# Experts' bias products inside the last attention pass, GpSimd's clearing away from the normalisations, and routing products on 32 rows

## The chip, the cores and the metric

One core of a Trainium2 chip runs the whole program in one launch. The metric is the time on the device in microseconds (us), a median of several runs. TensorE multiplies, VectorE and ScalarE work on its results, GpSimd (POOL in the profile) adds and clears buffers in SBUF, and SyncE issues the loads.

## The reference

A token array x of 4 x 256 tokens by 128 features goes through four layers. Each layer adds two gated sublayers, an attention over a context of the same size and a feed-forward block, each fed with x after a layer normalisation:

```
x = x + tanh(g_xattn[l]) * attention_l(layernorm(x), ctx)
x = x + tanh(g_ffn[l])   * feed_forward_l(x)
```

- Layer 0: 16 heads of width 8 with softmax; then two branches of 8 low-rank products with a cumulative sum over the tokens, weighted by a softmax router over 8 experts ("feed-forward 0").
- Layer 1: 16 heads of width 64 with squared ReLU scores under a mask ("attention 1"); then 8 experts with a layer normalisation of their own and a hard argmax choice ("the experts"): `h = (x - mu) * rsqrt(var) * gamma + beta`, `relu(h W1 + b1) W2 + b2`.
- Layer 2: narrow attention without weights, then one product with weights rounded to 4 bits.
- Layer 3: 16 heads of width 64 with clipped softmax ("attention 3"); then 8 gated experts of which two count for each token, and a shared one ("the mixture").

Everything is float32.

## The kernel before

Every engine has its own stream of instructions, written out by hand, and they meet at semaphores only. The activations stay in SBUF, transposed (features on 128 partitions, 1024 tokens along them) for the products and token by token for the normalisations. To keep float32 exact at the speed of a one-pass product, operands are split in a high and a low part and multiplied three times (`mm3`, lines 180 to 182).

A normalisation n (0 to 9) runs so: VectorE computes mean and variance (L220 to L225); GpSimd raises the variance to the power -1/2 (`norm_pool`, L241) while VectorE does something else (`meanwhile`: splitting the next weights); VectorE refines it (L230 to L233) and writes eight normalised tiles (L236); TensorE transposes each (`norm_pe`, L247) into banks 6 and 7; ScalarE copies them out (L256 to L260), and VectorE makes the low part (L270).

The work around the change, in the order of the program:

- **Clearing.** `small_pool` (L491, L493) clears two buffers of the narrow attention; it stands right behind the power of normalisation 0. `clear_pool` (L1130, L1132) stands behind the powers of normalisations 1, 3 and 9. It clears the accumulator `out_t` of the feed-forward block that follows, all 128 rows of the routing weights (`f_wt`, `g_wt`, `k_wt`) and, for the first two blocks, the router's stack `stk`; for feed-forward 0 it also sets the ones of the cumulative sum.
- **Attention 1 and 3** (`wide_pe` and its partners) go over four passes of four heads. A pass has eight steps g: the value product (L691), the scores of step g + 2 (L678), and in turn the projections of the next pass, the denominators (L704), the spread of their reciprocals (L711) and the output product (L719). In the last pass the projections of a next pass fall away.
- **Bias products** (`f1_shifts_pe`, L1242): the experts' beta goes through W1 in 32 products of one column. A float32 product counts as two instructions, so the trace has 64. They stand on TensorE between attention 1 and the transposes of normalisation 3. VectorE copies the 32 columns out of bank 4 (L1356) after that normalisation, before it forms the first biases.
- **Routing products** spread each expert's weight for a token over 128 partitions: a selection matrix times the transposed router stack. Only the first 32 rows of either hold anything (`stack_act` writes 32 rows), but all 128 are multiplied. They stand between three-product groups in feed-forward 0 (L1078: 4 passes x 4), in the experts (L1278: 8 pairs) and in the mixture (L1495: 8 pairs); L1099 is the same for the bias of feed-forward 0.

The loads are issued ahead by SyncE. That of the experts' weights is issued at 227.22 us and takes 12.2 us to land, so it is there before attention 1, whose first products start at 245.45 us.

## Time and profile before

| | |
|---|---|
| median of 3 runs | 1056.24 us (1052.09 to 1058.91) |
| the profiled execution's own time | 1057.06 us |
| its span in the trace | 1055.3 us |
| TensorE busy | 851.2 us (81% of the span) |
| VectorE busy | 757.6 us (72%) |
| ScalarE busy | 448.0 us (42%) |
| GpSimd busy | 164.3 us (16%) |

Times in the trace are from the start of the span. Engines are PE (TensorE; PEld is its weight load), DVE (VectorE), ACT (ScalarE), POOL (GpSimd). A line of a timeline gives start, duration, engine, source line, operation, output and input, the count, and in brackets the idle time ahead of it and the instruction that ended it. The duration of a product overlaps that of the next one, so the spacing of starts is what it costs.

### The profile page before, as it was taken

The page shows a single profiled execution, that of the slowest core. Times are in us where ns is not written, and L with a number is a line of the kernel's source. Part 1 is how long each engine was busy: PE and PEld are TensorE (multiplying, and loading weights), DVE is VectorE, ACT ScalarE, POOL GpSimd, SP SyncE. Part 2 cuts the span into 40 slices and gives each one's busy share as a digit, 9 for nine tenths or more (in the row PEclk, how much of TensorE's full clock was granted, in tenths as well). Part 3 has the DMA queues.
Part 4 walks back from the last instruction along what each step waited for, and adds up shares of the span by engine and source line. Part 5 has one row for each costly group of instructions (what it writes and reads, how often), then busy time and mean ns, then how long its engine had stood idle before and what let it go on. Part 6 is the DMA issues. An engine that isn't in the chain of part 4 may idle for free. (4 is left out here: it accounts for less than half of the span.)

```text
span 1055.3 us, 14982 instructions
## 1 busy us (share of the span) xinstructions
PE 851.2 (81%) x5078; PEld 611.0 (58%) x5078; DVE 757.6 (72%) x1388; ACT 448.0 (42%) x661; POOL 164.3 (16%) x131
## 2 busy tenths in 40 slices
PE   2688746875898898899966888558989957999996
PEld 2555435544565566777744655345666635777774
DVE  4688664766867767478876788667677674878785
ACT  2245413212444442189941544224434413555553
POOL 1000010001323222112230000113232230011112
PEclk9699966998999899599985999869999986999999
DMA  8000000030000000000020032000000000000000
GB/s 331 1 1 0 1 0 1 0 144 16 2 0 0 0 1 2 0 1 0 1 80 0 1 127 127 1 1 1 1 0 0 1 1 0 1 0 0 0 1 21
DMA packets 1915, 22.77 MB, mean 22 GB/s; under 512 B 208, under 2 KB 208, under 8 KB 1104
## 3 DMA queue, kind: packets, MB, share of 16 engines
q1 hardware_dynamic: 1872, 22.22, 5.2%
q8 instruction: 25, 0.41, 0.2%
q14 instruction: 18, 0.15, 0.0%
HBM read 21.69 MB, written 0.52 MB: 21 GB/s over the span
## 5 line engine op out<-in xcount | busy, mean ns | idle before, releaser
L180 PE MATMUL banks<-normed_t_high,work_split 128*128 128x512 f32 x260 | 116.5, 448 | 49.1 <-DVE normed_tokens L917 15.5
L851 POOL TENSOR_TENSOR work<-work 128x512 f32<-128x512 f32 x64 | 85.9, 1343 | 234.8 <-PE banks L704 146.5
L182 PE MATMUL banks<-normed_t_high,work_split 128*128 128x512 f32 x260 | 107.5, 414 | 0.0
L181 PE MATMUL banks<-normed_t_low,work_split 128*128 128x512 f32 x260 | 107.4, 413 | 0.0
L524 DVE TENSOR_REDUCE work<-banks 128x2 f32<-128x512 f32 x128 | 84.9, 687 | 27.0 <-PE banks L359 26.6
L180 PEld LDWEIGHTS banks<-normed_t_high,work_split 128*128 128x128 f32 x260 | 51.5, 198 | 73.4 <-issue 31.8
L471 ACT ACTIVATE work<-banks 128x1024 f32<-128x1024 f32 x64 | 65.3, 1024 | 47.7 <-PE banks L374 47.7
L180 PE MATMUL banks<-work_split 128*128 128x512 f32 x164 | 73.9, 451 | 12.7 <-DVE work_split L1179 6.8
L241 POOL TENSOR_TENSOR ln_rstd<-ln_var_eps,minus_half 128x8 f32<-128x8 f32 x10 | 17.9, 1789 | 392.6 <-DVE ln_var_eps L225 392.6
L1631 DVE TENSOR_TENSOR work<-work,banks 128x512 f32<-128x512 f32 x68 | 46.6, 687 | 38.8 <-ACT work L1520 38.4
L691 PE MATMUL banks<-work 128*64 128x256 f32 x512 | 70.6, 397 | 4.2 <-ACT work L811 4.2
L1520 ACT ACTIVATE work<-banks 128x512 f32<-128x512 f32 x68 | 40.6, 598 | 73.9 <-PE banks L182 73.9
L359 PE MATMUL banks<-work_split 128*128 128x256 f32 x256 | 60.7, 338 | 13.1 <-DVE work L524 10.2
L181 PE MATMUL banks<-work_split 128*128 128x512 f32 x164 | 66.6, 406 | 0.0
L182 PE MATMUL banks<-work_split 128*128 128x512 f32 x164 | 66.6, 406 | 0.0
L1379 DVE TENSOR_TENSOR work_split<-work,work_split 128x512 fp32r<-128x512 f32 x64 | 51.1, 799 | 21.4 <-ACT work_split L1306 21.1
L359 PEld LDWEIGHTS banks<-work_split 128*128 128x128 f32 x256 | 43.1, 211 | 36.2 <-DVE work L524 25.2
L678 PEld LDWEIGHTS banks<-work_split 64*128 64x128 f32 x768 | 49.4, 185 | 24.3 <-issue 23.9
L678 PE MATMUL banks<-work_split 64*128 64x256 f32 x768 | 62.1, 295 | 0.0
L182 PEld LDWEIGHTS banks<-normed_t_high,work_split 128*128 128x128 f32 x260 | 52.0, 200 | 12.8
L181 PEld LDWEIGHTS banks<-normed_t_low,work_split 128*128 128x128 f32 x260 | 52.1, 201 | 10.3 <-issue 1.2
L180 PEld LDWEIGHTS banks<-work_split 128*128 128x128 f32 x164 | 32.3, 197 | 41.9 <-DVE work_split L1594 17.1
(229 smaller groups left out, 1828.0 us busy)
## 6 DMA issues: line engine op xcount, KB each, us to landing
raw_b<-in_wf SPq DMA_DIRECT2D x1, 6528.0 KB, 19.4
raw_a<-in_wf SPq DMA_DIRECT2D x1, 4096.0 KB, 12.2
raw_a<-in_wf SPq DMA_DIRECT2D x1, 2048.0 KB, 13.2
raw_b<-in_wb SPq DMA_DIRECT2D x1, 2048.0 KB, 17.6
raw_a<-in_wb SPq DMA_DIRECT2D x1, 2048.0 KB, 7.8
small_operands<-in_small SPq DMA_DIRECT2D x1, 1600.0 KB, 7.2
residual<-in_x SPq DMA_DIRECT2D x1, 512.0 KB, 3.8
sublayer_out_t<-in_ctx_t SPq DMA_DIRECT2D x1, 512.0 KB, 8.0
```

The source lines that it names most:

```text
L180: nc.tensor.matmul(o, w[0], m[0], start=start, stop=False)
L181: nc.tensor.matmul(o, w[0], m[1], start=False, stop=False)
L182: return nc.tensor.matmul(o, w[1], m[0], start=False, stop=stop)
L359: last = nc.tensor.matmul(ps[:, 6 + n % 2, (j % 2) * S:(j % 2 + 1) * S], a_y[:, t * P:(t + 1) * P], a_km[j][:, (t // 2) * S:(t // 2 + 1) * S],
L471: nc.scalar.activation(a_p[u % 2], bank(2 * (u % 2), 2), ACT.Exp, scale=float(1.0 / np.sqrt(np.float32(DH8)))).then_inc(A["p"].sem, 1)
L524: nc.vector.tensor_reduce(a_nm[:, t, j0:j0 + 2], bank(6 + n % 2).rearrange("p (j k) -> p j k", j=2), AX.X, ALU.max, negate=True).then_inc( ...
L678: last = nc.tensor.matmul(ps[:, 2 * (g % 2) + h, kb * S:(kb + 1) * S], w_k[kt][rows, keys], w_q[qt][rows, b * S:(b + 1) * S], start=n == 0 ...
L691: last = nc.tensor.matmul(ps[DH * h:DH * (h + 1), 4, (b % 2) * S:(b % 2 + 1) * S], w_v[:, 2 * b + kb, (2 * p + h) * DH:(2 * p + h + 1) * D ...
L851: nc.gpsimd.tensor_tensor(w_ps[g % 2].rearrange("p (h q) -> p h q", h=2), v[:, :, 0, :], v[:, :, 1, :], ALU.add).then_inc(W["ps"].sem, 1)
L1379: nc.vector.tensor_tensor(g_a[n % 4][1], g_af[n % 4], g_a[n % 4][0].bitcast(F32), ALU.subtract)\
L1520: nc.scalar.activation(k_sg[n % 2], bank(n % 2), ACT.Silu).then_inc(K["sg"].sem, 1)
L1631: nc.vector.tensor_tensor(k_af[n % 2], k_sg[n % 2], bank(2 + n % 2), ALU.mult).then_inc(K["a"].sem, 1)
```

## The change

1. `f1_shifts_pe` is cut in four parts of two experts (8 products, 16 instructions each). They stand at the end of steps 4, 5, 6 and 7 of the last pass of attention 1, and write bank 7 instead of bank 4. VectorE copies the result out in `f1_first`, in the `meanwhile` of normalisation 3, ahead of the split of the first weights.
2. `small_pool(0)` goes ahead of the power of normalisation 0. `clear_pool` clears `out_t` alone: for feed-forward 0 before normalisation 1, as soon as the context that was loaded there has been used; for the two later blocks after GpSimd's first two additions of attention 1 and attention 3 (`between`). The ones are set apart, at another place of the work buffer, before that.
3. The routing weights and the stack are no longer cleared. The routing products read 32 rows of both operands instead.

```
-            for e in range(E):
+            for e in (2 * part, 2 * part + 1):
                 for f in range(NF):
-                    last = nc.tensor.matmul(ps[:, 4, e * NF + f:e * NF + f + 1],
+                    last = nc.tensor.matmul(ps[:, 7, e * NF + f:e * NF + f + 1],
...
                         if k >= 1:
                             output(i, k - 1)
+                    if beside is not None and not ahead and g >= 4:
+                        if g == 4:
+                            at(i, "el", 8)
+                        beside(g - 4)
...
         def f1_first(dve):
             dve.wait_ge(ld["f1"], 16)
+            dve.wait_ge(s_gb, 4)
+            nc.vector.tensor_copy(g_shift, ps[:, 7, 0:E * NF]).then_inc(s_gs, 1)
...
-                nc.tensor.matmul(bank(4 + h), f_sel[br], half(f_wt, h), start=True, stop=True)\
+                nc.tensor.matmul(bank(4 + h), f_sel[br][0:BLK, :], half(f_wt, h)[0:BLK, :], start=True, stop=True)\
...
-                            last = nc.tensor.matmul(bank(5 + h), g_sel[s], half(g_wt, h), start=True, stop=True)
+                            last = nc.tensor.matmul(bank(5 + h), g_sel[s][0:BLK, :], half(g_wt, h)[0:BLK, :], start=True, stop=True)
...
-                            last = nc.tensor.matmul(bank(6 + h), k_sel[s], half(k_wt, h), start=True, stop=True)
+                            last = nc.tensor.matmul(bank(6 + h), k_sel[s][0:BLK, :], half(k_wt, h)[0:BLK, :], start=True, stop=True)
...
-        def clear_pool(pool, n, t, *values):
-            for v, x in values:
-                nc.gpsimd.memset(v, x).then_inc(s_pcl, 1)
-            pool.wait_ge(s_pcl, t)
+        def clear_pool(pool, n):
             nc.gpsimd.memset(out_t[:, :], 0.0).then_inc(s_clear, 1)
             pool.wait_ge(s_clear, n + 1)
...
-            norm_pool(pool, 0)
             small_pool(pool, 0)
+            norm_pool(pool, 0)
             quant_pool(pool)
+            ones_pool(pool)
+            pool.wait_ge(s_va, 1)
+            pool.wait_ge(s_ctx, 1)
+            clear_pool(pool, 0)
             norm_pool(pool, 1)
-            clear_pool(pool, 0, 3, (f_ones, 1.0), (f_wt.bitcast(F32), 0.0), (stk, 0.0))
             norm_pool(pool, 2)
             wide_pool_init(pool, 0, 2)
-            wide_pool(pool, 0)
+            wide_pool(pool, 0, lambda: clear_pool(pool, 1))
             norm_pool(pool, 3)
-            clear_pool(pool, 1, 5, (g_wt.bitcast(F32), 0.0), (stk, 0.0))
```

Attention 3 and normalisation 9 change on GpSimd in the same way. VectorE's waits for the clearing ahead of the router stack of the experts and of the mixture are dropped.

## Rows read from the trace of the kernel before

**Rows 1.** Windows, inside the experts and the mixture; busy us by engine.

```profile
456.00:479.50 23.50, 23.42 (x100) 18.24 (x99) 19.82 (x30) 21.82 (x35) 6.30 (x4) 1.00 0.00 1
...
906.00:943.00 37.00, 36.23 (x150) 27.11 (x149) 29.63 (x47) 19.71 (x34) 5.11 (x5) 1.00 0.00 0
```

**Rows 2.** Timeline, TensorE, end of attention 1 and normalisation 3: start, us, instruction.

```profile
417.64 2.08 PE L719 MATMUL banks<-raw_b,work 128*128 128x128 f32 x8 [0.78 <-DVE work L910]
...
419.51 13.65 PE L1242 MATMUL banks<-small_operands,raw_a 128*128 128x1 f32 x64
...
433.02 1.95 PE L247 MATMUL banks<-small_operands,normed_tokens 128*128 128x128 f32 x8
```

**Rows 3.** Timeline, VectorE, the same stretch.

```profile
419.75 0.69 DVE L917 TENSOR_TENSOR normed_tokens<-normed_tokens,banks 128x512 f32<-128x512 f32 x1 [2.17 <-PE banks L719]
...
427.13 2.65 DVE L236 TENSOR_SCALAR normed_tokens<-residual,ln_mean_var,ln_rstd 128x128 f32<-128x128 f32 x8
...
439.89 0.23 DVE L1361 COPY router<-banks 128x64 f32<-128x64 f32 x1 [2.52 <-PE banks L1005]
```

**Rows 4.** Timeline, VectorE, normalisation 9, where no bias products stand.

```profile
870.67 2.14 DVE L236 TENSOR_SCALAR normed_tokens<-residual,ln_mean_var,ln_rstd 128x128 f32<-128x128 f32 x8
...
878.17 0.22 DVE L1575 COPY router<-banks 128x64 f32<-128x64 f32 x1 [2.95 <-PE banks L1005]
```

**Rows 5.** Source L236, normalisations 0, 1, 2, 9: ns min/median/max, first, last start.

```profile
L236 DVE TENSOR_SCALAR normed_tokens<-residual,ln_mean_var,ln_rstd x8: 328/332/1237, 13.6 to 16.1; 128x128 f32<-128x128 f32 x8
...
L236 DVE TENSOR_SCALAR normed_tokens<-residual,ln_mean_var,ln_rstd x8: 328/462/1047, 142.1 to 144.7; 128x128 f32<-128x128 f32 x8
...
L236 DVE TENSOR_SCALAR normed_tokens<-residual,ln_mean_var,ln_rstd x8: 340/342/347, 246.5 to 248.3; 128x128 f32<-128x128 f32 x8
...
L236 DVE TENSOR_SCALAR normed_tokens<-residual,ln_mean_var,ln_rstd x8: 328/335/544, 870.7 to 872.5; 128x128 f32<-128x128 f32 x8
```

**Rows 6.** Timeline, GpSimd, clearing beside normalisations 0 and 1.

```profile
12.96 1.83 POOL L491 MEMSET work<- 128x1024 f32 x2
...
142.90 0.98 POOL L1132 MEMSET sublayer_out_t<- 128x1024 f32 x1
```

**Rows 7.** Timeline, TensorE, last pass of attention 1.

```profile
410.14 1.13 PE L711 MATMUL banks<-work,small_operands 128*128 128x256 f32 x4 [0.82 <-DVE work L903]
...
415.73 1.13 PE L711 MATMUL banks<-work,small_operands 128*128 128x256 f32 x4 [1.79 <-DVE normed_tokens L917]
```

**Rows 8.** Timeline, VectorE, last pass of attention 1.

```profile
415.05 0.63 DVE L917 TENSOR_TENSOR normed_tokens<-normed_tokens,banks 128x512 f32<-128x512 f32 x1
```

**Rows 9.** Timeline, TensorE, sixteen loads of 128x128 at the full clock.

```profile
238.40 2.05 PE L285 MATMUL banks<-small_operands,sublayer_out_t 128*128 128x128 f32 x16 [1.38 <-DVE sublayer_out_t L1216]
```

**Rows 10.** Windows, end of attention 1; the granted clock follows POOL.

```profile
417.00:420.00 3.00, 2.36 (x11) 2.36 (x12) 0.83 (x2) 0.00 (x0) 0.00 (x0) 0.53 0.02 5
```

**Rows 11.** Timeline, TensorE, between tile shapes (rows*columns) in attention 1.

```profile
388.74 0.98 PE L678 MATMUL banks<-work_split 64*128 64x256 f32 x12
...
389.64 0.50 PE L180 MATMUL banks<-normed_t_high,work_split 128*128 128x512 f32 x1
...
389.98 0.40 PE L181 MATMUL banks<-normed_t_low,work_split 128*128 128x512 f32 x1
...
390.91 0.40 PE L182 MATMUL banks<-context_t_high,work_split 128*128 128x512 f32 x1
...
391.23 1.08 PE L691 MATMUL banks<-work 128*64 128x256 f32 x8
```

**Rows 12.** Timeline, TensorE, the routing products of feed-forward 0 and the experts.

```profile
204.18 0.39 PE L1078 MATMUL banks<-work_split 128*128 128x512 f32 x1
...
206.95 0.50 PE L180 MATMUL banks<-work_split 128*128 128x512 f32 x1 [1.52 <-DVE work_split L1179]
...
488.13 0.63 PE L1278 MATMUL banks<-work_split 128*128 128x512 f32 x2
```

**Rows 13.** Timeline, VectorE, waiting for the routing product of feed-forward 0.

```profile
204.68 0.69 DVE L1186 TENSOR_TENSOR work<-work,banks 128x512 f32<-128x512 f32 x1 [0.46 <-PE banks L1078]
```

More of the change, by code:

```diff
@@ L649, in wide_first_values_pe, with wide_pe @@
                 wide_values(n, n)
-        def wide_pe(pe, c, m, raw, r0):
+        def wide_pe(pe, c, m, raw, r0, beside=None):
             def at(i, name, k):
@@ L843, in wide_pool_init, with wide_pool @@
             pool.wait_ge(s_winit, c + 1)
-        def wide_pool(pool, c):
+        def wide_pool(pool, c, between):
             def add(i, g):
@@ L859, in wide_pool @@
             add(0, 1)
+            between()
             wide_passes(pool, body)
@@ L1031, in build @@
         f_u = [wf[:, 3072 + 128 * k:3200 + 128 * k] for k in range(2)]
-        f_ones = wf[:, 3328:3584]
+        f_ones = wf[:, 6208:6464]
         f_h = [wf[:, 4096 + 1024 * k:5120 + 1024 * k] for k in range(2)]
@@ L1098, in f0_pe @@
             for h in range(2):
-                last = nc.tensor.matmul(bank(6 + h), col("b_experts"), half(f_wt, h).bitcast(F32), start=True, stop=True)
+                last = nc.tensor.matmul(bank(6 + h), col("b_experts")[0:BLK, :], half(f_wt, h)[0:BLK, :].bitcast(F32),
+                                        start=True, stop=True)
             last.then_inc(s_fb, 1)
@@ L1125, in f0_weights, with ones_pool @@
             order.done(nc.vector.tensor_tensor(f_w[1], col("W_Q", 0, 4 * P), f_w[0].bitcast(F32), ALU.subtract))
-        def clear_pool(pool, n, t, *values):
-            for v, x in values:
-                nc.gpsimd.memset(v, x).then_inc(s_pcl, 1)
-            pool.wait_ge(s_pcl, t)
+        def clear_pool(pool, n):
             nc.gpsimd.memset(out_t[:, :], 0.0).then_inc(s_clear, 1)
             pool.wait_ge(s_clear, n + 1)
+        def ones_pool(pool):
+            nc.gpsimd.memset(f_ones, 1.0).then_inc(s_pcl, 1)
         def f0_dve(dve, order):
+            dve.wait_ge(s_pcl, 1)
             dve.wait_ge(s_clear, 1)
@@ L1219, in build @@
         G = signals("f1", E // 2, w=10, up=16, a=16, al=16, dn=16, cb=2, cc=2, t=4, acc=4)
-        s_gb = sem("f1_bias_product")
+        s_gb, s_gs = sem("f1_bias_product"), sem("f1_bias_copied")
         g_w = [(wr[:, 2048 * s:2048 * s + 1024], wr[:, 2048 * s + 1024:2048 * s + 2048]) for s in range(2)]
@@ L1236, in passes, with f1_shifts_pe @@
             body(PASSES - 1, True)
-        def f1_shifts_pe(pe):
-            pe.wait_ge(ld["f1"], 16)
-            for e in range(E):
+        def f1_shifts_pe(pe, part):
+            if part == 0:
+                pe.wait_ge(ld["f1"], 16)
+            for e in (2 * part, 2 * part + 1):
                 for f in range(NF):
-                    last = nc.tensor.matmul(ps[:, 4, e * NF + f:e * NF + f + 1],
+                    last = nc.tensor.matmul(ps[:, 7, e * NF + f:e * NF + f + 1],
                                             raw_a[:, e * W_F1 + f * P:e * W_F1 + (f + 1) * P], col("beta", e, 1),
@@ L1350, in f1_first, with f1_shifts_dve @@
             dve.wait_ge(ld["f1"], 16)
+            dve.wait_ge(s_gb, 4)
+            nc.vector.tensor_copy(g_shift, ps[:, 7, 0:E * NF]).then_inc(s_gs, 1)
             for k in range(4):
                 f1_piece(dve, 0, 0, k)
-        def f1_shifts_dve(dve, order):
-            dve.wait_ge(s_gb, 1)
-            order.step(nc.vector.tensor_copy(g_shift, ps[:, 4, 0:E * NF]))
+        def f1_shifts_dve(dve):
+            dve.wait_ge(s_gs, 1)
             f1_piece(dve, 0, 0, 4)
@@ L1368, in f1_dve @@
             order.step(nc.vector.tensor_tensor(ex, ex, oh, ALU.mult))
-            dve.wait_ge(s_clear, 2)
             split_stack(order, ex, 0, True)
@@ L1584, in f3_dve @@
             order.step(nc.vector.tensor_tensor(ex, ex, oh, ALU.mult))
-            dve.wait_ge(s_clear, 3)
             split_stack(order, ex, 0, True)
@@ L1706, in _ @@
             pool.wait_ge(s_init, 1)
+            small_pool(pool, 0)
             norm_pool(pool, 0)
-            small_pool(pool, 0)
             quant_pool(pool)
+            ones_pool(pool)
+            pool.wait_ge(s_va, 1)
+            pool.wait_ge(s_ctx, 1)
+            clear_pool(pool, 0)
             norm_pool(pool, 1)
-            clear_pool(pool, 0, 3, (f_ones, 1.0), (f_wt.bitcast(F32), 0.0), (stk, 0.0))
             norm_pool(pool, 2)
             wide_pool_init(pool, 0, 2)
-            wide_pool(pool, 0)
+            wide_pool(pool, 0, lambda: clear_pool(pool, 1))
             norm_pool(pool, 3)
-            clear_pool(pool, 1, 5, (g_wt.bitcast(F32), 0.0), (stk, 0.0))
             f1_pool(pool)
@@ L1724, in _ @@
             wide_pool_init(pool, 1, 8)
-            wide_pool(pool, 1)
+            wide_pool(pool, 1, lambda: clear_pool(pool, 2))
             norm_pool(pool, 9)
-            clear_pool(pool, 2, 6, (k_wt.bitcast(F32), 0.0))
             f3_pool(pool)
@@ L1781, in _ @@
             norm_dve_split(dve, order, 3, xh, xl)
-            f1_shifts_dve(dve, order)
+            f1_shifts_dve(dve)
             f1_dve(dve, order)
@@ L1830, in _ @@
             norm_pe(pe, 2, 2)
-            wide_pe(pe, 0, 2, raw_b, RB1)
-            f1_shifts_pe(pe)
+            wide_pe(pe, 0, 2, raw_b, RB1, lambda part: f1_shifts_pe(pe, part))
             norm_pe(pe, 3, 3)
```

## The prediction

> **What bounds the kernel now.** I read the page first (busy shares and the 40 slices), then windows of the steady loops, then timelines of each place that the change touches, one engine at a time. No engine bounds the whole; the bound moves from stage to stage. Inside the experts and the mixture TensorE is all but saturated: 23.42 of 23.50 us and 36.23 of 37.00 us busy [rows 1]. What is added to TensorE there lengthens the span, and clearing by GpSimd matters nothing there. In feed-forward 0 TensorE and VectorE wait for each other in turn: VectorE stands 0.46 us until the routing product is out [rows 13], TensorE 1.52 us until VectorE has split the next weights [rows 12]. In a normalisation everything hangs on a single chain, VectorE, TensorE, ScalarE, VectorE, so every delay counts in full. The place to look at is normalisation 3. The 64 bias instructions take TensorE from 419.51 to 433.02 us, and the transposes start only there [rows 2], though VectorE began the normalised tiles at 427.13 [rows 3].
>
> **Part 1a, what leaving normalisation 3 gives.** From the last addition of attention 1 (419.75) to the copy of the router's logits (439.89) it is 20.14 us [rows 3]. Normalisation 9 has the same steps without bias products: from the first normalised tile to the same copy 878.17 - 870.67 = 7.50 us [rows 4], where normalisation 3 has 439.89 - 427.13 = 12.76. About 0.2 us of the 7.50 are a blocked tile (544 instead of about 340 ns [rows 5]), so 7.3 is the free value. The start of the tiles stays 427.13 - 419.75 = 7.38 us behind the addition, plus about 0.2 for the new copy of the 32 biases: `meanwhile` ends after the power does, so the copy lies on the path. 20.14 - (7.38 + 0.2 + 7.3) = 5.25; I take **-5.2**. That the copy later in the old place falls away gives nothing, as VectorE waits 2.52 us right behind it for the logits.
>
> **Part 1b, what it costs in the last pass of attention 1.** First the price of a part, 16 instructions. At the low clock 13.51 us / 64 = 0.211 us each [rows 2]. At full clock half of that, 0.107, is the floor and 2.05 / 16 = 0.128 of the same weight loads with wider inputs the ceiling [rows 9]; a part is 1.71 to 2.05, and I take 1.85. The clock does stay full until 417, for the window behind it is the first that shows 0.53 of it [rows 10]. Now walk down the pass. Part 0 stands ahead of the value product of step 5, part 1 ahead of that of step 6: 3.7 us later. There TensorE had a pause of 0.82 us, until VectorE's reciprocal [rows 7]. The scores of step 7 come only 1.85 later, so the reciprocal does too, and the pause (0.9 from start to start) is filled: the spread is 3.7 - 0.9 = 2.8 late. Part 2 makes that 4.65. Part 3 falls in the second pause, 1.79 us, which waits for VectorE's addition [rows 7, 8]; that addition hangs on the denominators, 4.65 late themselves, and starts about 419.7 instead of 415.05, so the last spread starts at about 420.4 instead of 415.73: part 3 is hidden, parts 0 to 2 are not, save 0.9. The last output product takes 2.08 us at the low clock [rows 2]; with the pauses filled the clock should not yet have fallen, and half of it, 0.94 with rounding, comes back. 4.65 - 0.94 = **+3.7**, bounds +3.2 (floor price) and +5.3 (ceiling, no clock gained). TensorE queues values, scores and denominators behind the parts, and VectorE and ScalarE wait for those. So the move as a whole is worth only about -1.5 us: cover that was thought free is not, since TensorE sets the pace of this pass but for those two pauses.
>
> **Part 2, the clearing.** In normalisations 0 and 1 GpSimd's memsets [rows 6] hold up VectorE's tiles: one takes 1237 and 1047 ns instead of 340, and first to last start is 2.5 and 2.6 us instead of 1.8 [rows 5]. All tiles feed the chain at once. Normalisation 0 gives **-0.75**, since VectorE, idle until its first operand lands, leaves the early memsets free; normalisation 1 **-0.8**. Normalisation 9 gives the blocked tile and a little ahead of it, **-0.3**; the gain of normalisation 3 is in the -5.2, as its transposes run behind all tiles. Where do the memsets go? The 0.98 us over `out_t` [rows 6] go to about 24 us and twice behind the second addition of an attention, where GpSimd has to wait for the next denominators anyway. Each can cost between 0 and 0.98 us if it meets a VectorE instruction that it blocks. In the attentions VectorE then reads banks, which no row shows blocked: 0. Near 24 us it nears the masked keys: 0, with up to +1.0 kept for the range. Waits dropped on VectorE had been met long before, 0. The Trainium skill, SBUF — State Buffer, section "Who interferes with whom", has the one that comes second block fully when VectorE is in a two-port mode; the trace agrees with 1237 ns beside memsets of about 0.95 us [rows 5, 6]. By that rule alone, if each of the three moved memsets met such an instruction, the sum would be some 3 us higher.
>
> **Part 3, 32 rows.** This saves no time in a product: 512 columns stream either way, so 0 is gained on TensorE. But it changes the shape of the tile, between full-shape neighbours. The rows show what that costs at full clock. Ordinary starts are 0.23 apart. From a 64-row product (L678) to a 128-row one the first weights are not loaded ahead: 389.64 to 389.98 = 0.34; into another shape, 390.91 to 391.23 = 0.32 [rows 11]. A switch is about 0.105 us, 0.21 for a visit there and back. The routing products now have ordinary spacing, a pair at 488.13 costs what two neighbours cost [rows 12]. There are 16 visits in feed-forward 0 and 8 each in the experts and the mixture: 64 switches, at most 6.7 us. In feed-forward 0 each second visit's way back falls in the 1.52 us pause [rows 12], so 24 of 32 switches count, 2.5 us (VectorE waits for the product itself, so the way in counts). In the two others (16 visits, 32 switches) TensorE is saturated, 32 x 0.105 = 3.4; as short waits for VectorE there swallow part (0.77 us idle in the 37 [rows 1]), 2.9. Together **+5.4**, bounds 0 (the compiled shape stays 128 rows, or no switch is paid into a 32-row shape, which no row has) and 64 x 0.27 = 17.3 (a product waits out its neighbour: 0.50 long at the switch [rows 11] against a spacing of 0.23). I take the middle by the 64-row rows, the nearest kin. The Trainium skill, TensorEngine Tiling (Array Packing), "Key Properties", speaks against this part: changing the tiling mode drains the TensorE. A full drain would lead to the upper bound and a sum of about +14, the row's 0.105 to +5.4.
>
> **The sum.** -5.2 + 3.7 - 0.75 - 0.8 - 0.3 + 5.4 = +2.05 us. The profiled execution took 1057.06 (span 1055.3, 1.8 around it), so it would become 1059.1; that execution lies 0.8 above the median of the three, 1056.24. I give it against the median: **1058.3 us**. Under 1% (10.6 us) counts as no change.
>
> **The rivals.**
> - No switch is paid. For it: no row has 32 rows, and their operands stand in one place. Against: every change of shape in attention 1, into fewer rows or fewer columns, shows the 0.1. Then the sum is +2.05 - 5.4 = -3.35: 1052.9.
> - Slower: the drain. In the experts, the mixture and feed-forward 0 each routing product waits for the array to empty, and its follower again. It decides (over 1% slower) at (10.6 + 3.35) / 64 = 0.22 us a switch; at 0.27 it gives 1056.24 - 3.35 + 17.3 = 1070.2. Against it: 0.105 in rows 11.
> - The bias parts cost double: the clock falls inside the last pass, so a part is 3.4 us, all four reach past the pauses (13.5 - 2.6), and nothing comes back: +10.9 instead of +3.7, 1065.5. Against it: the clock held with the pauses, and parts only fill them.
> - The clock rises earlier in the experts. The clock is down from 417 us on [rows 10] and through the bias products [rows 2]; how soon it rises after normalisation 3 can differ with another history: up to some 2 us could come back there, or 1 be lost: 1056.3 to 1059.3. This lies in the forecast's own range.
>
> **How the numbers follow.** Forecast (own range 1054 to 1063, the bounds of part 1b and the start, and 2 us each way for the repeatability of three runs that lie 6.8 apart): 0.6. No switch paid, 1050 to 1056: 0.25. Drain: 0.06. Double price: 0.04. Something else: 0.05, split. A range of 1050 to 1064 leaves out the upper two, and some 0.05 elsewhere. Over 1% faster (below 1045.7) needs what no case has: 0.03. Over 1% slower (above 1066.8): the drain and half of the double price, 0.08. Within 1%: 0.89.
>
> **What would show it.** After the change: transposes (L247) of normalisation 3 about 0.6 us behind the first tile; the logits' copy 15 us behind the last addition of attention 1; each bias part 1.7 to 2.0 us, and that addition 3 to 5 us later against the pass's start; no tile over 0.4 us in normalisations 0, 1 and 9; the shape 32*128 at the routing products, and 0.32 to 0.34 instead of 0.23 between starts on either side. Wrong would be: ordinary spacing there, or more than 0.15; the parts at 0.21 us an instruction; a VectorE instruction held up near 24 us.

## The result, and the profile after

The changed kernel is slower. Its four executions have a median of 1070.78 us (1064.34 to 1076.2) against 1054.97 us (1052.09 to 1058.91) for the kernel before: ratio 1.0145, 95% interval 1.0077 to 1.0212. The forecast was 1058.3 us in a range of 1050 to 1064, so it missed. The profiled execution took 1064.34 us (span 1062.5, mean granted clock 0.903); the one of before took 1057.06 (span 1055.3). One execution of experiment 1 (1085.46 us) fell in a slower state of the chip and is left out of every number below.

The profiled execution is the fastest of the four, and TensorE spends less time at its low clock in it than in the profile of before (205 us against 211), so the +7.2 us between the two profiles is no net loss of clock. What the clock costs the other executions is read further below.

First I cut both spans at the ten places where VectorE takes a normalisation's variance (L225). After minus before, in us: attention 0 with the prologue -0.5, feed-forward 0 +7.6, attention 1 +1.8, experts -3.1, the middle stages together -0.15, attention 3 -0.5, mixture +2.2. Together +7.3, the difference of the spans but for rounding. So the loss sits mostly in feed-forward 0, where the only edits are the 32-row products and the clearing.

Feed-forward 0 after the change, timeline of TensorE; two visits to the 32-row shape in one period:

```profile
193.83 0.50 PE L180 MATMUL banks<-work_split 128*128 128x512 f32 x1 [1.32 <-DVE work_split L1187]
...
195.09 0.40 PE L182 MATMUL banks<-work_split 128*128 128x512 f32 x1
195.42 0.49 PE L1083 MATMUL banks<-work_split 32*128 32x512 f32 x1
195.84 1.12 PE L1091 MATMUL banks<-work 128*128 128x512 f32 x2
196.41 0.79 PE L180 MATMUL banks<-work_split 128*128 128x512 f32 x1
...
201.15 0.50 PE L180 MATMUL banks<-normed_t_high,work_split 128*128 128x512 f32 x1 [1.32 <-DVE work_split L1187]
```

Read the starts. Into the 32-row product it is 0.33 us instead of 0.23, out of it 0.42 instead of 0.23, and the product behind follows 0.57 after L1091 began (0.45 before): a visit costs 0.40 us. A period with two of them takes 201.15 - 193.83 = 7.32; in before the pause of 1.52 us that ends at 206.95 [rows 12] comes 6.76 after the last such one. That is +0.57 a period, eight periods, **+4.6 us**. VectorE shows it too, waiting 0.87 us for the product where it stood 0.46 [rows 13]:

```profile
191.56 0.69 DVE L1194 TENSOR_TENSOR work<-work,banks 128x512 f32<-128x512 f32 x1 [0.87 <-PE banks L1083]
```

In the experts the products come in pairs (TensorE, after):

```profile
455.98 0.39 PE L182 MATMUL banks<-normed_t_high,work_split 128*128 128x512 f32 x1
456.30 0.73 PE L1288 MATMUL banks<-work_split 32*128 32x512 f32 x2
456.96 0.51 PE L180 MATMUL banks<-work_split 128*128 128x512 f32 x1
457.30 0.40 PE L181 MATMUL banks<-work_split 128*128 128x512 f32 x1
```

From L182 to the L181 behind the pair it is 1.32 us; with the full shape four ordinary starts, 0.93 in before. So a pair costs +0.4: 0.1 in, 0.2 between the two and out, 0.1 at the next.

The rest of feed-forward 0 is TensorE's clock. Its granted value has two levels here, 0.50 (1.2 GHz, "the low level" below) and 1.00 (2.4 GHz). Windows of 4 us (the last three columns: granted clock, DMA share, GB/s), first after, then before:

```profile
180.00:184.00 4.00, 4.00 (x8) 2.43 (x9) 1.79 (x3) 0.60 (x1) 0.00 (x0) 0.50 0.00 0
184.00:188.00 4.00, 4.00 (x9) 2.03 (x7) 1.64 (x3) 0.60 (x1) 0.00 (x0) 0.50 0.01 2
...
208.00:212.00 4.00, 3.51 (x8) 2.03 (x8) 1.04 (x3) 0.60 (x1) 0.00 (x0) 0.59 0.00 0
```

```profile
180.00:184.00 4.00, 3.42 (x8) 2.77 (x9) 1.25 (x6) 0.60 (x1) 0.00 (x0) 0.50 0.00 0
184.00:188.00 4.00, 4.00 (x15) 2.84 (x15) 3.11 (x5) 0.89 (x2) 0.00 (x0) 0.87 0.00 0
...
208.00:212.00 4.00, 4.00 (x15) 2.43 (x13) 2.55 (x4) 1.15 (x2) 0.00 (x0) 1.00 0.00 0
```

The changed kernel begins the loop's products earlier (176.28 against 180.58 us), and yet stays at the low level until 188.3, 12.0 us into the loop; before it is 4.5 us. Then the clock falls once more at 208.7 us, inside the loop, which it never does in the profile of before. For these 3.4 us at the low level one period takes 217.31 - 208.49 = 8.82 us instead of 7.34, so they cost 1.5 us:

```profile
208.49 0.63 PE L180 MATMUL banks<-work_split 128*128 128x512 f32 x1 [1.32 <-DVE work_split L1187]
...
217.31 0.50 PE L180 MATMUL banks<-normed_t_high,work_split 128*128 128x512 f32 x1 [1.32 <-DVE work_split L1187]
```

Put together, feed-forward 0 is 3.7 us shorter ahead of the first routing product, as the clock's course differs there, 9.5 us longer from the first routing product to the last (57.4 instead of 47.9), and 1.8 us longer behind that, which the clock table below comes back to.

The last pass of attention 1 and normalisation 3 after the change, TensorE and then VectorE:

```profile
407.42 1.13 PE L711 MATMUL banks<-work,small_operands 128*128 128x256 f32 x4
408.38 1.84 PE L1252 MATMUL banks<-small_operands,raw_a 128*128 128x1 f32 x16
...
421.75 1.84 PE L1252 MATMUL banks<-small_operands,raw_a 128*128 128x1 f32 x16
423.70 2.07 PE L711 MATMUL banks<-work,small_operands 128*128 128x256 f32 x4
426.55 2.07 PE L719 MATMUL banks<-raw_b,work 128*128 128x128 f32 x8 [0.78 <-DVE work L915]
436.50 2.27 PE L247 MATMUL banks<-small_operands,normed_tokens 128*128 128x128 f32 x8 [7.87 <-DVE normed_tokens L236]
```

```profile
428.66 0.69 DVE L922 TENSOR_TENSOR normed_tokens<-normed_tokens,banks 128x512 f32<-128x512 f32 x1 [2.16 <-PE banks L719]
...
436.10 2.14 DVE L236 TENSOR_SCALAR normed_tokens<-residual,ln_mean_var,ln_rstd 128x128 f32<-128x128 f32 x8
...
443.56 0.23 DVE L1372 COPY router<-banks 128x64 f32<-128x64 f32 x1 [2.74 <-PE banks L1010]
```

Each part takes 1.84 us, as assumed. From the last addition to the logits' copy it is 443.56 - 428.66 = 14.90 instead of 20.14 [rows 3]: -5.24. But the clock falls behind part 3, and the last spread and the last output product run at the low level (2.07 us each; the spread took 1.13 in [rows 7], the output product 2.08 in [rows 2]). From the spread of step 4 to the last addition it is 407.42 to 428.66 = 21.24, in before 403.59 to 419.75 = 16.16: **+5.1**. The spread of step 4 in before:

```profile
403.59 1.13 PE L711 MATMUL banks<-work,small_operands 128*128 128x256 f32 x4
```

Attention 1 as a whole is only 1.8 us longer, because 6.8 us at the low level that start 119 us behind normalisation 2 in before don't occur after the change.

The tiles of normalisations 0 and 1 are no longer held up (VectorE, after; normalisations 0 and 1 took 2.84 and 2.91 us in before for the same eight):

```profile
13.65 2.14 DVE L236 TENSOR_SCALAR normed_tokens<-residual,ln_mean_var,ln_rstd 128x128 f32<-128x128 f32 x8
...
141.74 2.14 DVE L236 TENSOR_SCALAR normed_tokens<-residual,ln_mean_var,ln_rstd 128x128 f32<-128x128 f32 x8
```

### The profile page after: what moved, and what is told of

The parts are those of the page before. It is cut to its first block and busy times, and to the rows that moved or that the text cites. A ratio compares the mean times of both kernels' runs of the same rounds, so it can differ in the third digit from the quotient of the medians.

```text
span 1062.5 us, 14977 instructions
## 1 busy us (share of the span) xinstructions
PE 857.1 (81%) x5078; PEld 601.9 (57%) x5078; DVE 754.8 (71%) x1388; ACT 449.3 (42%) x661; POOL 162.2 (15%) x126
## 5 line engine op out<-in xcount | busy, mean ns | idle before, releaser
L181 PE MATMUL banks<-normed_t_low,work_split 128*128 128x512 f32 x260 | 107.6, 414 | 0.0
L182 PE MATMUL banks<-normed_t_high,work_split 128*128 128x512 f32 x260 | 107.5, 414 | 0.0
L182 PE MATMUL banks<-work_split 128*128 128x512 f32 x164 | 66.8, 408 | 0.0
L181 PE MATMUL banks<-work_split 128*128 128x512 f32 x164 | 66.7, 407 | 0.0
L359 PEld LDWEIGHTS banks<-work_split 128*128 128x128 f32 x256 | 42.6, 209 | 36.7 <-DVE work L524 25.6
L247 PE MATMUL banks<-small_operands,normed_tokens 128*128 128x128 f32 x64 | 16.8, 440 | 53.6 <-DVE normed_tokens L236 53.6
L182 PEld LDWEIGHTS banks<-normed_t_high,work_split 128*128 128x128 f32 x260 | 52.0, 200 | 12.7
L181 PEld LDWEIGHTS banks<-normed_t_low,work_split 128*128 128x128 f32 x260 | 52.1, 200 | 10.6 <-issue 1.5
```

The source lines that it names most:

```text
L181: nc.tensor.matmul(o, w[0], m[1], start=False, stop=False)
L182: return nc.tensor.matmul(o, w[1], m[0], start=False, stop=stop)
L359: last = nc.tensor.matmul(ps[:, 6 + n % 2, (j % 2) * S:(j % 2 + 1) * S], a_y[:, t * P:(t + 1) * P], a_km[j][:, (t // 2) * S:(t // 2 + 1) * S],
```

## The experiments

A table first, as all twelve are read against each other. "Ratio" is the time over that of the kernel before, with its 95% interval. The last three columns split the difference of the mean execution from the mean of the 69 executions of before. Those 69 give a line: the time grows by 0.39 us for each us that TensorE spends at the low level (2 x (1 - mean granted clock) x span), with 0.96 us of scatter around it; they run from clock 0.894 at 1062.6 us to 0.908 at 1049.1. "Clock" is 0.39 times the added time at the low level, "rest" what is left. That the line of the kernel before holds for the others too is an assumption, so the split is an estimate.

```
kernel           executions  median us  ratio [95%]               difference = clock + rest
change, again      6         1071.22    1.0152 [1.0114, 1.0189]    +15.2 = +4.1 +11.1
32 rows, all       5         1076.13    1.0158 [1.0105, 1.0212]    +17.7 = +7.8  +9.8
bias only         12         1057.21    1.0011 [0.9987, 1.0034]     +1.2 = +0.3  +0.8
clearing only     12         1053.47    0.9981 [0.9960, 1.0001]     -2.1 = -1.8  -0.3
all but rows      13         1052.64    0.9969 [0.9946, 0.9991]     -2.6 = -2.9  +0.3
32 rows, ff0       4         1069.24    1.0150 [1.0095, 1.0205]    +13.3 = +7.8  +5.5
32 rows, experts   6         1064.48    1.0088 [1.0053, 1.0122]     +8.2 = +2.8  +5.4
small visit        10        1062.79    1.0066 [1.0041, 1.0091]     +6.8 =  0.0  +6.9
64 rows, ff0       8         1062.14    1.0068 [1.0041, 1.0094]     +7.0 = +1.4  +5.7
long visit         6         1067.09    1.0114 [1.0085, 1.0142]    +11.4 = +2.0  +9.5
late bias         10         1052.66    0.9980 [0.9957, 1.0003]     -2.5 = -0.5  -2.0
split bias        12         1050.74    0.9961 [0.9938, 0.9983]     -4.8 = -1.0  -3.8
```

**1. The 32 rows alone,** in all four places: this one, and likewise `b_experts` with `f_wt`, `g_sel` with `g_wt` and `k_sel` with `k_wt`.

```diff
-nc.tensor.matmul(bank(4 + h), f_sel[br], half(f_wt, h), start=True, stop=True)
+nc.tensor.matmul(bank(4 + h), f_sel[br][0:BLK, :], half(f_wt, h)[0:BLK, :], start=True, stop=True)
```

> The kernel before with the 32-row routing products alone; the clearing and the bias products stay as they were. Theory S (each visit to the 32-row shape costs time on TensorE, and in feed-forward 0 more than the 0.21 us of the prediction, since the profile after shows 0.10 on the way in, 0.19 on the way out and 0.11 more between the next two float32 products; besides, the clock of TensorE falls in that loop): +8 to +14 us on the kernel before, most of it in feed-forward 0, +1 in the experts and +2 in the mixture. Rival N (the loss comes from the moved clearing or the bias products): within 2 us of before.

Measured: 1.0158, as much as the whole change and more than the +8 to +14 us expected. This part alone carries the loss.

**2. The bias products alone.** The new `beside` argument, its calls, the bank and the copy; nothing else.

> The kernel before with the bias products alone moved into the last pass of attention 1. Theory S: -1.5 us in all, +3 to +4 from the start of the last pass to the last addition, -5 in normalisation 3. Rival N: the pass loses more than the normalisation gains, +5 or more.

Measured: 1.0011, no difference (the -1.5 us expected lie at the edge of the interval). Spread of step 4 to last addition 21.25 us, logits' copy 15.47 behind it: what normalisation 3 gives back the pass takes. The clock fell as the last spread began, so all of it ran at the low level:

```profile
417.84 2.08 PE L711 MATMUL banks<-work,small_operands 128*128 128x256 f32 x4
```

**3. The clearing moved, with 128-row products.** As their other 96 rows are read, `f_wt`, `g_wt` and `k_wt` are still cleared, but at free places.

```diff
+pool.wait_ge(A["s"].sem, A["s"].at(0, NG, 0))
+nc.gpsimd.memset(f_wt.bitcast(F32), 0.0).then_inc(s_pcl, 1)
-wide_pool(pool, 0)
+wide_pool(pool, 0, lambda: clear_pool(pool, 1, g_wt.bitcast(F32), stk))
```

> The kernel before with GpSimd's clearing alone moved, the routing products on 128 rows: their weights' buffers are cleared in GpSimd's idle stretches too (that of feed-forward 0 once the narrow attention has read its last keys). Theory S: -2 to -3 us, in normalisations 0, 1, 3 and 9, and feed-forward 0 as long as before. Rival N: a memset now holds up VectorE elsewhere, 0 or slower.

Measured: 0.9981, its interval just reaches 1. Most of its 2.1 us come with a higher clock: in feed-forward 0 the low level lasts 23.9 us instead of 34.5, and the stage is 3.7 us shorter, where none was expected. Clearing away from the normalisations needs no 32 rows.

**4. All but the rows.** Both of the above together.

> The kernel after with the routing products back on 128 rows and their buffers cleared in idle stretches: bias products and clearing moved. Theory S: -3.4 us on the kernel before, as the sum of the prediction without its third part, and 12 to 18 us faster than the kernel after. Rival N: it stays near the kernel after, 1065 or more.

Measured: 0.9969. The two other parts together are worth some 3 us; the change differs from this kernel by the 32 rows and the clears that they spare, and lies at +15. Here the clock held in the pass until the last output product (1.64 us), and spread to addition is 19.88 us, +3.7, the forecast's figure; in experiment 2 and in the change it is +5.1. So the price of the pass hangs on where the clock falls:

```profile
420.51 1.13 PE L711 MATMUL banks<-work,small_operands 128*128 128x256 f32 x4
422.42 1.64 PE L719 MATMUL banks<-raw_b,work 128*128 128x128 f32 x8 [0.78 <-DVE work L915]
```

**5. and 6. The 32 rows by place.** Only L1078 (feed-forward 0); only L1278 and L1495 (experts and mixture).

> The kernel before with 32-row routing products in feed-forward 0 alone (its bias product L1099 stays on 128 rows). Theory S: nearly all of the +20 us of the 32-row products arises here, +12 to +17: about 4.6 from the visits themselves (0.57 for each pair of products, eight pairs, read from the profile after) and the rest from stretches of the loop at half clock, which differ from run to run, so the times scatter over 10 us and more. Rival E (the loss is spread by the number of visits, 16 of 32 here): +8 to +10, with the clock full in the loop.

> The kernel before with 32-row routing products in the experts and the mixture alone. Theory S: +3 to +4 us (16 visits of 0.2 us each, little absorbed), full clock, small scatter. Rival E: +10.

Measured: 1.0150 and 1.0088. The first lies in its expected range, but its profile, of the fastest of four executions, has a full clock in the loop and only +6.4 us; the second lies between the two expectations. The "rest" of the two, 5.5 and 5.4, adds up to 10.9 (9.8 in experiment 1). In the traces feed-forward 0 shows the same period as the change (7.34 us), 8 x 0.57 = 4.6; the experts' stage grew by 2.3 us and the mixture's by 2.5, 4.8 together (1.4 and 3.4 in experiment 1, 4.8 again) for 16 pairs at 0.4 = 6.4; that short waits swallowed the difference is my reading, no run shows it. So the switches themselves cost 9.4 us by the traces and 10 to 11 by the executions.

**7. A visit added, none of the work taken away.** The full routing product stays, and a 32-row product of 8 columns is put ahead of it.

```diff
+nc.tensor.matmul(ps[:, 4 + h, 0:8], f_sel[br][0:BLK, :], f_wt[0:BLK, h * HALF:h * HALF + 8],
+                 start=True, stop=True)
 nc.tensor.matmul(bank(4 + h), f_sel[br], half(f_wt, h), start=True, stop=True)
```

> The kernel before with, ahead of each of the 16 routing products of feed-forward 0, one more product of 32 rows and 8 columns, which the full one then overwrites; the routing product keeps its 128 rows. So TensorE changes shape there and back as often as with 32-row products, but no long product runs on a part of the rows. Theory D (the changes of shape make the loss, of time and of clock): like rows32_ff0, +10 or more, with half clock in the loop. Rival R (the long product on a quarter of the rows makes the clock fall): +4 to +6 from the visits alone, the clock full, small scatter.

Measured: 1.0066, +6.8 us, all of it "rest", the clock as before, so near rival R:

```profile
195.03 0.50 PE L180 MATMUL banks<-work_split 128*128 128x512 f32 x1 [1.52 <-DVE work_split L1181]
...
196.62 0.27 PE L1078 MATMUL banks<-work_split 32*128 32x8 f32 x1
196.82 0.50 PE L1080 MATMUL banks<-work_split 128*128 128x512 f32 x1
...
202.55 0.50 PE L180 MATMUL banks<-normed_t_high,work_split 128*128 128x512 f32 x1 [1.52 <-DVE work_split L1181]
```

Eight columns take 0.20 us from start to start; the period is 7.52, +0.77, eight times 6.2 us. A product with next to nothing in it costs as much as one with 512 columns gets dearer. So the price does not hang on streaming 512 columns. What an added product of 8 columns in the full shape would cost was not run.

**8. 64 rows in the same place.** `[0:64, :]` for `[0:BLK, :]` at L1078.

> The kernel before with the routing products of feed-forward 0 on 64 rows: the same changes of shape as with 32. Theory S (half as many rows left idle in the long product): visits as dear, +4.6 us, and the clock falls less than with 32 rows; +5 to +9, between tiny32_ff0 and rows32_ff0. Rival (the height makes no difference to the clock): like rows32_ff0, +12.

Measured: 1.0068; period 213.48 - 206.13 = 7.35, as with 32 rows:

```profile
206.13 0.51 PE L180 MATMUL banks<-normed_t_high,work_split 128*128 128x512 f32 x1 [1.32 <-DVE work_split L1179]
...
207.73 0.49 PE L1078 MATMUL banks<-work_split 64*128 64x512 f32 x1
...
213.48 0.50 PE L180 MATMUL banks<-work_split 128*128 128x512 f32 x1 [1.32 <-DVE work_split L1179]
```

The direct price of a switch is thus the same for both heights. The ratio of experiment 5 is higher by its clock alone (+7.8 against +1.4, "rest" 5.5 against 5.7), by the split of the table.

**9. A long visit added.** A 32-row product of 512 columns ahead of the full one, so that no full-height work is missing and TensorE streams more.

```diff
+nc.tensor.matmul(bank(4 + h), f_sel[br][0:BLK, :], half(f_wt, h)[0:BLK, :], start=True, stop=True)
 nc.tensor.matmul(bank(4 + h), f_sel[br], half(f_wt, h), start=True, stop=True)
```

> The kernel before with, ahead of each routing product of feed-forward 0, one more product of 32 rows and all 512 columns, which the full one then overwrites; the routing product keeps its 128 rows. Against tiny32_ff0 only the number of columns changes, 8 to 512. Theory A (a long product on few rows itself makes the clock fall): +8 us by its own time (0.2 us more than tiny32_ff0 in each of 16) and some 5 more by the clock, with half clock in the loop. Theory B (the clock fell because full-height work was missing): +8 us, clock full in the loop, small scatter.

Measured: 1.0114; period 7.99, +1.23, eight times 9.8 (its "rest" is 9.5):

```profile
207.01 0.50 PE L180 MATMUL banks<-normed_t_high,work_split 128*128 128x512 f32 x1 [1.52 <-DVE work_split L1180]
...
208.61 0.49 PE L1078 MATMUL banks<-work_split 32*128 32x512 f32 x1
...
215.00 0.50 PE L180 MATMUL banks<-work_split 128*128 128x512 f32 x1 [1.52 <-DVE work_split L1180]
```

Neither expectation holds as written: the clock stays full inside the loop, but it comes late at the loop's start.

**The clock in feed-forward 0, all fourteen profiles.** For each I read windows of 1 us over the stage, and of 0.25 us from the loop's first product until the granted clock was full. The low-level sums are good to about 1 us.

```
kernel             stage us   us at the low level   first product to full clock, us
before              104.16        34.5                 4.5
clearing only       100.46        23.9                 5.0
late bias           100.37        23.9                 4.75
split bias          100.49        23.9                 5.0
bias only           104.18        34.8                 4.0
32 rows, experts    104.16        34.7                 4.25
all but rows        104.95        40.0                 5.25
64 rows, ff0        112.03        41.0                 4.25
small visit         111.90        37.5                 4.75
32 rows, ff0        108.61        33.1                 7.5
long visit          117.13        41.0                11.5
32 rows, all        115.35        52.5                11.25
change              111.75        41.3                12.0
change, again       114.74        48.1                11.5
```

The last column parts them cleanly. The five kernels with a 32-row product of 512 columns in the loop wait 7.5 to 12.0 us for the full clock; the nine others, the small visit and the 64 rows among them, 4.0 to 5.25. In the long visit no full-height product is missing, so that one is left out can't be the reason. On top come short falls inside the loop: one and two in the two profiles of the change, two with 64 rows, one in the small visit and in "32 rows, all", none in the other nine. In the change's two and in "32 rows, all" the clock also falls 8.0, 7.9 and 8.5 us ahead of the stage's end. These three are the only kernels whose bias product (L1099 of before) reads 32 rows too; in the other eleven the clock is still full when the stage's output products (L285) run. After the change, and then in experiment 5, which has 32 rows in the loop but 128 in the bias product:

```profile
240.44 1.98 PE L1104 MATMUL banks<-work_split,small_operands 32*128 32x512 f32 x4 [0.78 <-DVE sublayer_out_t L1202]
243.80 3.78 PE L285 MATMUL banks<-small_operands,sublayer_out_t 128*128 128x128 f32 x16 [1.38 <-DVE sublayer_out_t L1224]
```

```profile
241.32 1.98 PE L1099 MATMUL banks<-work_split,small_operands 128*128 128x512 f32 x4 [0.78 <-DVE sublayer_out_t L1194]
244.69 2.05 PE L285 MATMUL banks<-small_operands,sublayer_out_t 128*128 128x128 f32 x16 [1.38 <-DVE sublayer_out_t L1216]
```

The bias product itself takes as long as before, but the output products behind it take 3.78 us instead of 2.05 in all three: +1.7 us.

Two numbers give the stage's length roughly: 0.57 us a period (0.77, 1.23 in the added visits) and 0.39 for each us at the low level. For the change against experiment 3: 4.6 + 0.39 x 17.4 = 11.4, measured 11.3; for its second profile 4.6 + 0.39 x 24.2 = 14.0, measured 14.3. The worst fit is "all but rows" against experiment 3: 0.39 x 16.1 = 6.3, measured 4.5.

**10. The bias behind the pass.** All but rows, with part 0 before the last spread, parts 1 to 3 behind the last output product, and the copy behind VectorE's four pieces.

```diff
-                    if beside is not None and not ahead and g >= 4:
+                    if beside is not None and not ahead and g == 7:
...
                 output(i, 3)
+                if beside is not None and not ahead:
+                    for part in range(1, 4):
+                        beside(part)
```

> The kernel all_but_rows with the bias products laid later: part 0 in the pause before the last spread, parts 1 to 3 behind the last output product, where TensorE has nothing to do until the tiles of normalisation 3; VectorE's copy behind the split of the first weights instead of ahead of it. Theory S (parts ahead of values and scores cost their time on the path): the last addition of attention 1 comes some 3.5 us earlier than in all_but_rows and the transposes do not wait, so 3 to 4.5 us faster, 1048 to 1050. Rival: the clock falls behind the last output product, three parts then last 10 us and the transposes wait: 0 to 2 us slower than all_but_rows.

Measured: 0.9980, so the rival holds: no faster than experiment 4. The pass is back at its old length (16.17 us), but the three parts run at the low level, 48 instructions in 10.24 us:

```profile
416.54 10.24 PE L1255 MATMUL banks<-small_operands,raw_a 128*128 128x1 f32 x48
427.92 2.27 PE L247 MATMUL banks<-small_operands,normed_tokens 128*128 128x128 f32 x8 [1.14 <-DVE normed_tokens L236]
```

The transposes start 11.2 us behind the end of the last output product instead of 7.9, and the logits' copy comes 18.19 us behind the addition (20.14 before, 14.90 in the change). Pass and normalisation together are 34.4 us, in experiment 4 19.9 + 14.9 = 34.8: the two ends of the trade cost about the same.

**11. The bias split to fit.** One expert into the first pause, two before the last spread, one before the last output, four behind it; the copy after the normalised tiles, in bank 1.

```diff
+                        if beside is not None and not ahead and g == 6:
+                            at(i, "y", 8)
+                            beside((0,))
...
+                if beside is not None and not ahead:
+                    beside((1, 2))
                 at(i, "acc", 3)
                 spread(i, 3)
+                    beside((3,))
...
                 output(i, 3)
+                    beside((4, 5, 6, 7))
```

> The kernel all_but_rows with the bias products cut by expert and laid in TensorE's pauses: one expert ahead of the spread of the third reciprocal, two ahead of the last spread, one ahead of the last output product, four behind it. They write bank 1, so that VectorE copies them out behind normalisation 3 as before the change. Theory S (what costs is what stands ahead of work that is waited for): the last addition comes at most 0.5 us later than before instead of 3.7 to 5.1, four experts last 6.8 us at the low clock and end ahead of the first tile, and the logits come 14.7 us behind the addition; 1047 to 1050. Rival (the gain of the pause is given back by the clock elsewhere): 1052 to 1054, as all_but_rows.

Measured: 0.9961 (0.9938 to 0.9983), the fastest median of this study, 1050.74 us, a little above the 1047 to 1050 expected. Each piece lies in a pause:

```profile
404.80 1.05 PE L1258 MATMUL banks<-small_operands,raw_a 128*128 128x1 f32 x8
...
409.33 1.84 PE L1258 MATMUL banks<-small_operands,raw_a 128*128 128x1 f32 x16
411.29 1.13 PE L711 MATMUL banks<-work,small_operands 128*128 128x256 f32 x4
412.25 1.22 PE L1258 MATMUL banks<-small_operands,raw_a 128*128 128x1 f32 x8
413.34 2.06 PE L719 MATMUL banks<-raw_b,work 128*128 128x128 f32 x8
415.18 6.82 PE L1258 MATMUL banks<-small_operands,raw_a 128*128 128x1 f32 x32
423.20 2.27 PE L247 MATMUL banks<-small_operands,normed_tokens 128*128 128x128 f32 x8 [1.20 <-DVE normed_tokens L236]
```

From the spread of step 4 (399.14) to the last addition (415.43) it is 16.29 us, as before, and the logits' copy comes 14.84 later, as in the change: the four experts' 6.82 us at the low level run beside VectorE's statistics. Next to nothing is paid on either side.

**12. The change once more,** the same program, for a second profile of it.

> The kernel after once more, unchanged, beside the others of this set. Theory S: 1065 to 1076, the single runs far apart, the slower ones with the lower mean clock. Rival (its first four runs were a chance): below 1062.

Measured: 1.0152, in the expected range and as the first time. The direct costs repeat; the clock's course differs in places: in the last pass of attention 1 it holds to the end.

## Why the prediction was wrong

**What bounds the kernel, part 1a, part 2.** These steps held. Normalisation 3 gave 5.24 us for a forecast of 5.2. The eight tiles of normalisations 0 and 1 became 0.70 and 0.77 us shorter, for 0.75 and 0.8. No instruction was held up near 24 us; the memset over `out_t` costs nothing there. Normalisation 9 gave less, 0.11 us from variance to logits' copy (11.20 to 11.09) for 0.3. That clearing also brings an earlier full clock in feed-forward 0 (experiment 3) was not in it.

**Part 1b.** The step "with the pauses filled the clock should not yet have fallen" gave 0.94 us back. A part's price was right (1.84 for 1.85), but the clock fell at the last spread in two of the four profiles with the parts placed so: +5.1, not +3.7. Where it fell only in the last output product (experiment 4) it was +3.7, and in the change's second profile, where it held throughout, +3.2 (411.41 to 430.81). So the size was off by 1.4 us in the first profile and by -0.5 in the second, inside the bounds of 3.2 and 5.3.

**Part 3 is where the forecast broke.** Its term was +5.4, and two things were missing.

The first is a mis-sized price. "A switch is about 0.105 us, 0.21 for a visit there and back" counted only the gaps directly at the shape's edges. At the edges themselves it is 0.10 in and 0.10 (experts) to 0.19 (feed-forward 0) out, but the start behind the first full product is late by another 0.11, and in a pair the second 32-row product starts 0.34 behind the first instead of 0.23, another 0.10. The hint stood in my own rows: after the return to the full shape the first product is 0.50 long, and its follower starts 0.34 behind it instead of 0.23 [rows 11, 12]. A visit costs 0.40 us, a pair 0.4. Also, the pause was not free cover: it shrank by only 0.2 us, from 1.52 to 1.32, for what was a second way back. Measured: 4.6 us in feed-forward 0 for 2.5, and 4.8 in experts and mixture (experiment 6) for 2.9; 9.4 in all for 5.4. The sum also counted 32 visits and left out the narrowed bias product of feed-forward 0. The upper bound of 17.3 took it in, but the range did not: I gave the drain a chance of 0.06 and left its values out, where anything between 0.105 and 0.27 us a switch was as open.

The second was not in the sum at all: the 32-row products cost clock. The forecast held the clock of feed-forward 0 as given. In the executions the change spends 10.2 us more at the low level than before, by the table's line 4.0 us of time, and the rows alone 20.1 us, 7.8 us of time. The fourteen profiles show where: the clock rises 7 us later at the loop's start, falls again inside it (1.5 us for one such fall), and falls behind the 32-row bias product (1.7 us).

By the terms of the sum, with what was measured: -5.2 + 5.1 - 0.7 - 0.8 - 0.1 + 9.4 + 4.0 = +11.7 us. The mean execution lies 14.9 above before. The terms are not free of overlap: the +5.1 of the pass holds time at the low clock that the 4.0 counts again, so more than the 3.2 between may be missing. It is within what the interval of the ratio leaves open (+8 to +22 us), and I don't assign it.

**The rivals.** No switch is paid: wrong, the starts around the 32-row products are 0.33 and 0.42 us apart instead of 0.23. The drain: its mechanism is nearer than I took it. The Trainium skill, TensorEngine Tiling (Array Packing), "Key Properties", says that changing the tiling mode drains the TensorE; the trace agrees in kind, as neither the first product of a new shape nor the first behind it overlaps its neighbour as ordinary ones do, at 0.10 to 0.19 us an edge rather than 0.27. The drain was to decide at 0.22 us a switch; measured were 9.4 / 64 = 0.15, and the kernel became over 1% slower only together with the clock. Double price of the bias: half true, the clock fell, but behind the parts. The clock earlier in the experts: it did come back some 5 us earlier after normalisation 3 (21 us behind L225 against 27), but the stage as a whole has only 3 us less at the low level.

**What stays open.** Why a 32-row product of 512 columns delays the clock's rise, and one of 8 columns or of 64 rows does not, isn't settled, and each kernel but the change has one profile only. That 32 rows in the bias product bring the fall behind it rests on three profiles with it against eleven without; no run changes that product alone. "All but rows" spends 40.0 us at the low level in this stage without any such product, ahead of the loop, so other history moves the clock as well. Experiment 5's whole executions lost more clock (7.8 us) than experiment 9's (2.0), with four and six executions; I would not build on that difference.

## What to carry to other kernels

Count a narrower tile between full ones as a visit that makes several starts late (here 0.40 us in all), not as one product that got smaller; 32 rows saved nothing here, as the columns were the same. If rows are narrowed only to spare a clearing, move the clearing instead: it cost nothing behind the second addition of an attention. Small products moved into pauses should be cut to each pause's size, and the rest put where the chain runs on another engine; of three placements only that one lengthened neither the pass nor the normalisation, though by the ratios (0.9961 against 0.9969 and 0.9980) the three can't be told apart.

## What the runs showed of the hardware

- A tile shape costs the same for 64 and 32 rows (periods of 7.35 and 7.34 us), and an eight-column product in it 0.20 us from start to start.
- A second product of the same 32-row shape starts 0.34 us behind the first, where full ones start 0.23 apart. The Trainium skill, TensorE: Matmul & The Clock Gate, "Part 3: Packing small matmuls — row/col tiling", has weight loads overlap a running product only when the row group differs. The trace does not agree: both weight loads of the pair lie on the same 32 rows and are done at 456.59, 0.29 us behind the first product's start, while that product runs from 456.30 to 456.80 and the second starts at 456.64 (ends of products are modelled). TensorE's weight loads (PEld), after:

```profile
456.30 0.29 PEld L1288 LDWEIGHTS banks<-work_split 32*128 32x128 f32 x2 [0.36 <-issue]
```

- 0.39 us of the kernel before's time go with each us that TensorE spends at the low level, and this goes with nearly all scatter between its executions (0.96 us left of a range of 13.5). Inside the loop of feed-forward 0 the price is 1.5 us for 3.4.
- The clock's course mostly repeats with the program, and small edits move it at places that they don't touch: in feed-forward 0 the low level lasts 34.5 to 34.8 us in three kernels that differ only later, 23.9 in three that share the moved clearing; a fourth with that clearing, "all but rows", has 40.0.
